# Attention scores from float32r operands in 32-row groups, with the operand slots and the row maxima sent by GpSimd

### Which function is being tuned?

```python
xq, xk, xv = (einsum('bsh,oh->bso', x, w).reshape(B, S, 16, 8) for w in (wq, wk, wv))
xq, xk = apply_rope(xq, cos, sin), apply_rope(xk, cos, sin)
scores = einsum('bqhd,bkhd->bhqk', xq, xk) / sqrt(8)
probs = softmax(scores, axis=-1)
out = einsum('bhqk,bkhd->bqhd', probs, xv).reshape(B, S, 128)
x = layernorm(x + einsum('bso,ho->bsh', out, wo))
x = layernorm(x + einsum('bsi,oi->bso', x, sign(ffn_weight)))
```

### What does the change do?

q and k are cut into two float32r parts instead of three bfloat16 ones, so three products of parts replace six, and a head has 32 rows (8 features times 4 kinds) instead of 64. Four heads stand in the four quarters of the rows; the two pairs of heads of a stage lie in opposite halves, and the halves swap from stage to stage. Scores run eight steps ahead instead of nine, so the scores and the shifted scores of one step lie in opposite halves. The high part sent is q or k itself and the low part is float32, both cast by the DMA that places them. So the placing, the gathers from HBM and the sending of the maxima move to GpSimd's queue; writes to HBM scratch stay on SyncE. The maxima are cut in two steps instead of four, and turned as float32 two steps ahead instead of three. The second batch's values, the joined weights and some projections move behind the first scores, and several filler matmuls go.

```diff
-TERMS_Q = [1, 2, 0, 0, 0, 1]
-TERMS_K = [0, 0, 0, 1, 2, 1]
+TERMS_Q = [0, 0, 1]
+TERMS_K = [0, 1, 0]
 TERMS = len(TERMS_Q)
+PARTS = 2
 
 
 HALF = P // 2
-ROW_KINDS = 8
+ROW_KINDS = 4
+HEAD_ROWS = HD * ROW_KINDS
+MAX_APART = HEAD_ROWS // PARTS
 MAX_KIND = TERMS
-MAXIMA = 2 * TILES
+MAX_ROWS = 2 * PARTS * TILES
 SPARE_STAGE = STAGES - 1
 
 
 
-LEAD = 9
-TURN = 3
-
-WARM, LIGHT_WARM, WARM_MORE, PAUSE = 11, 2, 2, 3
+LEAD = 8
+TURN = 2
+
+WARM, PAUSE = 9, 3
...
-HIGH, MIDDLE, LOW = 0, 1, 2
-PLACED_BY_SP, PLACED_BY_ACT, PLACED_BY_POOL = 6, 1, 5
-PLACED_STAGES, SECOND_BY_SP, SECOND_BY_POOL = 2, 9, 3
+HIGH, LOW = 0, 1
+PLACED, PLACED_STAGES = 6, 2
...
-MSPLIT_STEPS, NORM_STEPS = 4, 2
-SETUP_ALL = 10
+MSPLIT_STEPS, NORM_STEPS = 2, 2
+SETUP_ALL = 8
...
-SPREADS_AT = {9: [(0, 0), (1, 0)], 13: [(0, 1), (0, 2), (1, 1), (1, 2)]}
-SPARE_ROWS_AT = {1: 0, 5: 1}
+SPREADS_AT = {-2: [(0, 1, 0), (0, 1, 1)], 10: [(1, 0, 0), (1, 1, 0)], 14: [(1, 0, 1), (1, 1, 1)]}
+SPARE_ROWS_AT = {2: 0, 6: 1}
 
 
 W_ROUNDS, INPUT_ROUNDS = 3, TILES // 2 + 1
 ROUNDS = W_ROUNDS + INPUT_ROUNDS
-ROUNDS_AT = [-8, -7, -3]
-LATE_RAWS_AT = [-6, -5]
-
-
-FILLERS_AT = {-4: 1, -1: 1, 0: 2, 1: 2, 2: 2, 3: 2, 4: 2, 5: 2}
-
-ROPE_AT = [-9, -4]
-REST_AT = [-1, 7]
-LOW_AT = [9, 11]
-HIGH_AT = [-5, 6]
-MIDDLE_AT = [8, 9]
-
-GATHER_AT = {1: 2, 5: 3, 17: 4, 25: 5, 33: 6, 41: 7}
+JOIN_AT, ROUNDS_AT = -8, [-7, -6, -1]
+LATE_RAWS_AT = [-5, -4]
+LATE_VALUES_AT = -3
+
+
+FILLERS_AT = {0: 2, 1: 2, 2: 2, 3: 2, 4: 2, 5: 2}
+
+TURNS_AT = {-8: [(0, 0), (0, 1), (0, 2)], -1: [(1, 0)], 1: [(1, 1)], 5: [(1, 2)]}
+HIGH_AT = [-4, 8]
+LOW_AT = {7: 0, 11: 1}
+
+GATHER_AT = {3: 2, 13: 3, 19: 4, 27: 5, 35: 6, 43: 7}
...
-        qk_slot = sb("qk_slot", [P, STAGES, 2, PAIRS, SEQ], bf16)
+        qk_slot = sb("qk_slot", [P, STAGES, 2, SEQ], fp32r)
         v_slot = sb("v_slot", [P, V_SLOTS, TILES, GH, 32])
         neg_max = sb("neg_max", [P, 3, 2, TILES])
-        max_rest = sb("max_rest", [P, 2, TILES])
-        max_parts = sb("max_parts", [P, 2, ROW_KINDS, TILES], bf16)
-        max_t = sb("max_t", [ROW_KINDS * MAXIMA, 2, P], bf16)
+        max_parts = sb("max_parts", [P, 2, PARTS, TILES])
+        max_t = sb("max_t", [MAX_ROWS, 2, P])
...
-        def rows_of(h):
-            return slice(HALF * h, HALF * h + HALF)
+        def rows_of(m, u, h):
+
+            first = HALF * (u ^ m % 2) + HEAD_ROWS * h
+            return slice(first, first + HEAD_ROWS)
+
+        def max_rows_of(m, u):
+            first = HALF * (u ^ m % 2) + MAX_KIND
+            return slice(first, first + HALF - MAX_KIND, MAX_APART)
 
         def terms_of(side, part):
             return [term for term, n in enumerate((TERMS_Q, TERMS_K)[side]) if n == part]
 
-        def place(queue, m, side, part, done):
-
-            queue.wait_ge(part_ready[0][side][part], 1 if part == LOW and side == Q_SIDE else PIECES[0])
-            rows = slice(GH * HD * m, GH * HD * (m + 1))
-            for term in terms_of(side, part):
-                queue.dma_start(qk_slot[term:P:ROW_KINDS, m, side, :, :], parts[rows, 0, side, part, :]).then_inc(done, 16)
+        def part_of(b, side, part):
+            return (rope_r, rope_low)[part][:, b, side, :]
+
+        def wait_for_part(queue, b, side, part):
+            if part == HIGH:
+                queue.wait_ge(turned[b][side], PIECES[b])
+            else:
+                queue.wait_ge(low_ready[b][side], 1)
...
+            sp.wait_ge(table_cleared, 1)
+            sp.dma_start(table_rows[0:TABLE_ROWS, :], table.bitcast(bf16)).then_inc(table_in, 16)
+            sp.dma_start(wk[:, :, :], wk_t).then_inc(w_in[1], 16)
...
-                if (n := half_at(at, -TURN)) is not None:
-
-                    m, u = divmod(n, PAIRS)
-                    sp.wait_ge(maxima_read, n + 1)
-                    sp.dma_start(qk_slot[MAX_KIND:P:ROW_KINDS, m, 0, u, :].rearrange("p (t c) -> p t c", t=TILES),
-                                 max_t[:, n % 2, :]).then_inc(mrow_done[n % 2], 16)
-                if n == 0:
-                    for part in (HIGH, MIDDLE, LOW):
-                        spread(0, K_SIDE, part)
-                for side, part in SPREADS_AT.get(at, []):
-                    spread(1, side, part)
-                if at in GATHER_AT:
-                    gather(GATHER_AT[at])
+                if at in SPREADS_AT:
+                    sp.wait_ge(maxima_read, (at + TURN) // TILES + 1)
+                    for b, side, part in SPREADS_AT[at]:
+                        spread(b, side, part)
...
-                rows = rows_of(h)
-                pe.matmul(bank, qk_slot[rows, m, 1, u, P * c:P * c + P], qk_slot[rows, m, 0, u, :],
+                rows = rows_of(m, u, h)
+                pe.matmul(bank, qk_slot[rows, m, 1, P * c:P * c + P], qk_slot[rows, m, 0, :],
                           start=True, stop=True).then_inc(t_full, 1)
...
-                    if m == 0:
-                        pe.wait_ge(placed_by_pool, PLACED_BY_POOL * 16)
-                        pe.wait_ge(placed_by_act, PLACED_BY_ACT * 16)
-                    if m == 1:
-                        pe.wait_ge(second_by_pool, SECOND_BY_POOL * 16)
-                    pe.wait_ge(gather_done[m], (PLACED_BY_SP, SECOND_BY_SP, 2)[min(m, PLACED_STAGES)] * 16)
+                    pe.wait_ge(gather_done[m], (PLACED if m < PLACED_STAGES else 2) * 16)
                 for h in (1, 0):
-                    rows = rows_of(h)
-                    mm = pe.matmul(pair[:, h, :], qk_slot[rows, m, 0, u, P * c:P * c + P], qk_slot[rows, m, 1, u, :],
+                    rows = rows_of(m, u, h)
+                    mm = pe.matmul(pair[:, h, :], qk_slot[rows, m, 0, P * c:P * c + P], qk_slot[rows, m, 1, :],
                                    start=True, stop=True)
...
-                pe.transpose(bank[0:ROW_KINDS * MAXIMA, 0:P // 2].bitcast(bf16),
-                             max_parts[:, :, :, :].rearrange("p h a t -> p (h a t)"), ident_b[:, :]).then_inc(maxima_full, 1)
+                pe.transpose(bank[0:MAX_ROWS, 0:P], max_parts[:, :, :, :].rearrange("p h a t -> p (h a t)"), ident[:, :]) \
+                    .then_inc(maxima_full, 1)
...
-            light(LIGHT_WARM, 7)
             pe.wait_ge(table_in, 16)
             for swapped in range(2):
                 pe.matmul(banks[:, 3 + swapped, :], table_rows[:, SEQ + P * swapped:SEQ + P * swapped + P], table_rows[:, 0:SEQ],
                           start=True, stop=True).then_inc(table_full, 1)
-            warm_up(WARM_MORE)
             pe.wait_ge(x_in[0], 16)
             pe.wait_ge(w_in[Q_SIDE], 16)
             for swapped in range(2):
                 for n in range(PIECES[0]):
                     pe.matmul(projected(Q_SIDE, swapped, n)[0], wq[:, swapped, :], x_all[:, 0, piece(0, n)],
                               start=True, stop=True).then_inc(qk_full, 1)
-            light(PAUSE - 1, 7)
             pe.wait_ge(w_in[K_SIDE], 16)
             pe.wait_ge(table_read, 2)
             for swapped in range(2):
                 pe.matmul(banks[:, 2 + swapped, :], wk[:, swapped, :], x_all[:, 0, :], start=True, stop=True).then_inc(qk_full, 1)
-            pe.wait_ge(x_in[1], 16)
+            light(PAUSE, 7)
             pe.wait_ge(qk_read, 2 * PIECES[0])
+            join_weights(0)
             pe.wait_ge(w_in[2], 16)
-            join_weights(0)
-            join_weights(1)
-            light(PAUSE, 0)
             pe.wait_ge(qk_read, 3 * PIECES[0])
             values(0)
             light(PAUSE, 0)
+            join_weights(1)
+            pe.wait_ge(x_in[1], 16)
             raw_projection(0)
             light(PAUSE, 0)
-            join_weights(2)
             raw_projection(1)
-            pe.wait_ge(qk_read, 4 * PIECES[0])
-            values(1)
-            light(2, 0)
...
             def high(b, side):
                 for n in range(PIECES[b]):
                     act.wait_ge(turned[b][side], n + 1)
-                    act.copy(parts[:, b, side, HIGH, piece(b, n)], rope_r[:, b, side, piece(b, n)]).then_inc(part_ready[b][side][HIGH], 1)
-
-            def middle(b, side):
-                for n in range(PIECES[b]):
-                    act.wait_ge(rest_ready[b][side], n + 1)
-                    act.copy(parts[:, b, side, MIDDLE, piece(b, n)], rope_rest[:, side, piece(b, n)]) \
-                        .then_inc(part_ready[b][side][MIDDLE], 1)
+                    act.copy(rope_high[:, b, side, piece(b, n)].bitcast(fp32r), rope_r[:, b, side, piece(b, n)]) \
+                        .then_inc(high_ready[b][side], 1)
 
             def round_read(n):
...
-            def minus_high(side):
-                for n in range(PIECES[0]):
-                    dve.wait_ge(part_ready[0][side][HIGH], n + 1)
-                    dve.tensor_tensor(rope_rest[:, side, piece(0, n)], rope_r[:, 0, side, piece(0, n)],
-                                      parts[:, 0, side, HIGH, piece(0, n)], ALU.subtract).then_inc(rest_ready[0][side], 1)
-
             def low(side):
```

(135 more changed lines are left out.)

75 lines of the change are left out of this document (31 added, 44 removed).

### What does the profiler show before the change?

One profiled execution on the slowest core, in us unless ns is written; L12 is line 12 of the kernel. 1 busy time (PEld: TensorE's weight loads), 2 busy tenths in 40 slices (PEclk: granted clock), 3 DMA queues, 4 the chain that ended last, 5 costly groups with the idle time before them and its releaser, 6 DMA issues.

```text
span 120.9 us, 2425 instructions; the slowest of 8 cores (119.5 to 120.9 us)
## 1 busy us (share of the span) xinstructions
PE 113.2 (94%) x870; PEld 38.9 (32%) x870; DVE 93.8 (78%) x115; ACT 88.2 (73%) x185; POOL 42.0 (35%) x117
## 2 busy tenths in 40 slices
PE   6999899999999999998999999899999989999940
PEld 2254535523222232222322223322322232332530
DVE  6328953999999999998999999899899890350350
ACT  4032553353899999998899999889999888883451
POOL 1081799989620933310302112031030221006030
PEclk9999999999999999999999999999999999999997
DMA  3860144833865665942006006003200000000202
GB/s 89 216 234 0 43 98 109 220 57 116 157 168 148 213 179 119 238 110 76 7 5 170 14 5 167 14 5 104 75 5 11 3 5 5 1 5 0 87 0 87
DMA packets 10156, 10.18 MB, mean 84 GB/s; under 512 B 2300, under 2 KB 7712, under 8 KB 10144
## 3 DMA queue, kind: packets, MB, share of 16 engines
q1 hardware_dynamic: 9552, 9.46, 29.9%
q0 software_dynamic: 256, 0.26, 0.9%
q10 hardware_dynamic: 336, 0.30, 0.8%
HBM read 4.25 MB, written 4.72 MB: 74 GB/s over the span
## 4 chain that ended last, share of the span: by engine, by line
PE 83%; ACT 8%; DVE 5%; issue 1%; POOLq 1%; POOL 0%
PE banks L526 21%; PE banks L486 16%; PE banks L506 10%; PE banks L560 6%; PE banks L536 6%; ACT probs L750 5%; PE banks L603 4%; PE banks L619 4%; PE banks L614 3%; DVE neg_max L882 3%; PE banks L599 2%; PE banks L543 2%; PE banks L607 2%; PE banks L640 2%; PE banks L551 1%; PE banks L634 1%
## 5 line engine op out<-in xcount | busy, mean ns | idle before, releaser
L882 DVE TENSOR_REDUCE neg_max<-banks 128x2 f32<-128x1024 f32 x64 | 74.5, 1220 | 2.4 <-PE banks L506 2.2
L750 ACT ACTIVATE probs<-banks 128x512 f32<-128x512 f32 x128 | 68.4, 597 | 6.1 <-PE banks L486 4.1
L486 PE MATMUL banks<-qk_slot 64*128 64x512 bf16 x128 | 38.3, 382 | 1.3 <-ACT probs L750 1.3
L506 PE MATMUL banks<-qk_slot 64*128 64x512 bf16 x128 | 35.6, 382 | 0.3 <-DVE neg_max L882 0.2
L526 PE MATMUL banks<-probs,v_slot 128*32 128x256 f32 x400 | 31.3, 390 | 0.0
L1021 POOL CAST max_parts<-neg_max 128x8 bf16<-128x8 f32 x16 | 3.0, 189 | 48.6 <-DVE neg_max L882 48.5
L486 PEld LDWEIGHTS banks<-qk_slot 64*128 64x128 bf16 x128 | 8.7, 93 | 26.9 <-ACT probs L750 18.1
L526 PEld LDWEIGHTS banks<-probs,v_slot 128*32 128x32 f32 x400 | 8.2, 108 | 17.1 <-issue 9.7
L506 PEld LDWEIGHTS banks<-qk_slot 64*128 64x128 bf16 x128 | 6.8, 93 | 4.1 <-DVE neg_max L882 3.1
L536 PE MATMUL banks<-probs,v_slot 128*32 128x512 f32 x56 | 7.0, 601 | 0.0
L603 PE MATMUL banks<-warm 128*128 128x512 bf16 x13 | 5.5, 594 | 0.9 <-POOL warm L962 0.9
(11 more groups left out here) (95 smaller groups left out, 107.6 us busy)
## 6 DMA issues: line engine op xcount, KB each, us to landing
qk_slot<-qk_scr SPq DMA_DIRECT2D x12, 256.0 KB, 3.8
qk_scr<-parts SPq DMA_DIRECT2D x4, 384.0 KB, 4.4
qk_scr<-qk_slot SPq DMA_DIRECT2D x4, 256.0 KB, 4.2
qk_scr<-parts SPq DMA_DIRECT2D x4, 256.0 KB, 4.2
x_all<-x_t SPq DMA_DIRECT2D x2, 256.0 KB, 4.1
qk_scr<-parts SPq DMA_DIRECT2D x4, 128.0 KB, 3.9
qk_slot<-parts SPq DMA_DIRECT2D x15, 32.0 KB, 1.9
qk_slot<-parts POOLq DMA_DIRECT2D x8, 32.0 KB, 1.9
```

The costliest lines, as they stand in the source:

```text
L486: pe.matmul(bank, qk_slot[rows, m, 1, u, P * c:P * c + P], qk_slot[rows, m, 0, u, :], start=True, stop=True).then_inc(t_full, 1)
L506: mm = pe.matmul(pair[:, h, :], qk_slot[rows, m, 0, u, P * c:P * c + P], qk_slot[rows, m, 1, u, :], start=True, stop=True)
L750: act.activation(probs[:, m % 2, c, u, h, :], next(shifted_banks), ACT.Exp, scale=SCALE).then_inc(p_ready, 1)
L882: dve.tensor_reduce(neg_max[:, n % 3, :, c], score_pair(step), AX.X, ALU.max, negate=True).then_inc(s_read, 1)
```

### What were the times without the change?

| | |
|---|---|
| time, median of 3 runs | 122.78 us (122.54 to 124.33) |
| the profiled execution's own time | 122.74 us |
| span of its slowest core | 120.9 us (all cores 119.5 to 120.9) |
| TensorE matmul busy | 113.2 us (94%) |
| VectorE busy | 93.8 us (78%) |
| ScalarE busy | 88.2 us (73%) |
| GpSimd busy | 42.0 us (35%) |
| chain that ended last | PE 83%, ACT 8%, DVE 5% |

### Faster or slower?

The changed kernel takes 150.68 us (149.57 to 157.57), the kernel before 122.72 us: a ratio of 1.22, interval 1.207 to 1.236. It is slower by 28 us, and the prediction of 119.0 us lies on the other side. Executions of one kernel differ with the clock that the cores of a die are granted, so a median stands with its range, and where it matters the fastest execution stands beside it.

The account below looks back on a forecast made before the run. It took VectorE, at 1.17 us a step, with TensorE close at 1.11, to bound the middle, so gains had to come from the ends: 122.8 - 0.5 (middle) - 2.7 (front) - 0.8 (tail) + 0.2 (waits) = 119.0 us, range 116.2 to 123.5.

Parts of the forecast that it names:

- 0.2 us for all waits: Added to the sum: 0.2 us lost to waits on the late gather of stage 3, or on the maxima.
- What bounds the middle: Middle: VectorE's 1.17 us a step against TensorE's 1.11, so only about 1 us to give back, 0.5 counted.
- TensorE's saving of 0.2 us a step: Middle: four row groups together save TensorE some 0.2 us a step, if float32r streams as fast as bfloat16.
- The shorter lead of the maxima: Middle, rival: 2.9 us against two steps; unbuffered, fifteen halves cost 9 us less gains, ending near 127; no separate chance.
- 1.9 us for a landing: Landing time of 1.9 us, counted for stage 0's placing transfers and in the maxima's 2.9 us.
- The front: Before the first reduction: fewer placing transfers and one splitting round less start VectorE about 2.7 us earlier.
- The tail: After the last maxima: eight shifted steps instead of nine, same chunks of values, about 0.8 us saved.

### Why was the prediction wrong?

**The main cause.** TensorE lost its clock and twice stood still. The prediction's sum had no term for either: it kept every engine's pace as it was and put 0.2 us for all waits. The changed kernel's profile grants TensorE 0.81 from 10 us on and for 10 to 31 us of this, by core, 0.50, where the kernel before has 1.00 up to its last matmul. The 28.2 us of the slowest core can be divided by cores of other runs; this is an estimate, as they ran on different chips, and it takes the slowest core of each kind.

- 9.5 us stay at full clock and with no halt over 1.7 us: three cores take 129.5 to 130.4 us with the old fillers back and no scratch writes in the loop, against 119.5 to 120.9 before. The parts below on the matmuls and on the maxima say what they are.
- 6.3 us come with 0.81: 136.4 and 136.7 us for two cores at 0.81 to the end, without such writes and without the fillers.
- 12.4 us come with the halts and with 0.50: 149.1 us in the slowest core of the changed kernel.

So some 19 of the 28 us are clock and halts, and some 10 are lost without them too. In the kernel before TensorE needed 1.11 us of a step and VectorE 1.17, so there was little room: at 0.81 the 1.11 us become 1.37 and TensorE is the limit. In the changed kernel VectorE waits 23.0 us for TensorE, where it waited 2.2. Two parts of the change bring it. First, it took away fillers, among them light ones of 32 rows, around the dense projections of q and k. The same fillers taken out of the kernel before, with nothing else changed, brought 0.81 at 10 us to one die in the profiled execution, which then took 132.5 to 133.0 us against 118.9 to 121.3 on the other, and to two to six cores in each of the other four: 134.8 us in all. On another chip this edit gave 123.4 us at full clock. Secondly, it brought two halts of TensorE of 2.3 to 3.1 us in each core, and after them the clock is 0.50 for 3 to 17 us. With both removed (the old fillers put back, no scratch writes in the loop, so that the second batch reads the first one's rows) no core was granted 0.81, neither long halt was left, and the kernel took 138.9 us where the changed one took 155.4 on the same chip (138.3 and 148.8 in the fastest executions). The halts do not explain all of the half clock. In the slowest core of the changed kernel 17 of its 31 us at 0.50 came with no halt ahead, and in the kernel without scratch writes one core stood at 0.50 from 19.5 to 43 us, 24.00 of 24.00 us busy.

The Trainium skill, "TensorE: Matmul & The Clock Gate", in the section "Seeing it yourself", tells of a peak-current limit that takes a whole die to 13/16 of the clock, 0.81, when three or more of its cores run dense matmuls. The level agrees with the 0.81 here. The whole die does not: in one execution of the kernel before without fillers, cores 2 to 5 were at 0.82 and the other four at 0.99.

**What bounds the middle: right, and not followed through.** The prediction read that VectorE's 1.17 us a step was the limit, with TensorE at 1.11, and so that the middle could give back only 1 us. It did not ask what happens if TensorE gets slower. Instead of giving back 0.5 us, the middle grew from 78.1 to 102.9 us. With 5% between two engines, the price of a slower clock had to be a rival.

**TensorE's saving of 0.2 us a step: mis-sized.** It rested on float32r as fast as bfloat16, which no row showed, and on four row groups at once. Four float32r matmuls that start together at full clock take 0.42 to 0.43 us, where four bfloat16 ones on two row groups took 0.54: a saving of 0.11. A float32r weight load takes 0.18 us against 0.09, and it stands ahead of the group. The streaming is not at half rate: the four took 0.49 us at 0.81 and 0.73 at 0.50, where half rate alone would take 0.53 and 0.86. When ScalarE releases a bank late, as in each step that also turns maxima, the fourth matmul starts 0.45 us after the others and the group costs 0.87 us. Four steps so take 4.95 us (70.34 to 75.29) instead of 4.67 to 4.73, about 4 us over the sixteen fours. Scores read as bfloat16 views of the same rows, which halves the load, gave 141.3 us on a chip at 0.81; between cores with the same 10 us of half clock that is 5 to 7 us less than in the changed kernel.

The Trainium skill, in the same page's section "Weight-path perf modes — Fast Weight Load (FWL) and DoubleRow", says that the fast weight load is on for 128 columns of any type but FP32. The loads of 0.18 and 0.09 us fit it if float32r counts as FP32 here, which no run tells apart.

**The shorter lead of the maxima: the rival that the prediction named and set aside.** It priced turning, copying and landing at 2.9 us against two steps and counted on VectorE's two buffered pairs to absorb the missing 0.6 us. They do not: at 4.95 us for four steps against VectorE's 4.68, TensorE has nothing in hand to fill them again. At full clock and without scratch writes, TensorE waited eight times for maxima, 6.4 us in all. A wait of 1.27 us reached VectorE as 1.01 us. The rival's price for these waits, 9 us, was of the size of the 6.4 measured. With this and the slower groups of matmuls the middle at full clock is 89.7 us instead of 78.1.

**A transfer that was first in its queue.** The prediction took 1.9 us for a landing, the median of a quiet time. It did not see that the maxima leave SyncE's queue, where they stood ahead of the scratch writes, and now share the DMA engines with writes released by the same event. The landing took up to 4.3 us instead of 2.7, and two halts of TensorE came of it. With no such writes in the loop the longest was 2.8 to 3.3 us by core, and both halts were gone. That was the start of most half clock: the cores of the changed kernel had 10 to 31 us at 0.50 (median 24), and those without the writes 0 to 7 us (median 3), with two exceptions of 10 and 24. Writes held back until the maxima sent before them had landed did not cure it: the longest landings were 3.0 to 5.4 us, and TensorE halted beside later maxima instead.

**The front: right.** The first reduction came at 17.0 us instead of 20.7, 3.7 us sooner where 2.7 was forecast. But with the fillers put back it came at 17.9 us in the core read at full clock, so some 0.9 us of this was bought with the fillers, and they cost the clock.

**The tail: wrong.** It was to be 0.8 us shorter with a lead of eight. At full clock it took 22.4 us against 22.1, so the lead gave nothing, and at 0.50 and 0.81 it took 29.2 in the slowest core and 24.9 in six of the others, which were at 0.81.

Still open: which filler prevents 0.81, why one of the chips grants 1.0 without them, what brings 0.50 without a halt, and what sets how long it lasts. With the scratch writes held back its sum went from 7 to 31 us by core. The change also took away fillers behind the projections and at two steps of the lead; they were never put back, and much of the half clock without a halt begins near there, at about 18 us. A lead of three steps for the maxima, and maxima sent again from SyncE's queue, were not tried either.

### What carries over to other kernels?

Where TensorE and another engine are within a few per cent, price a change also at a lower granted clock: a filler that computes nothing may be what holds the clock, as it was on one chip here, and a halt of 3 us costs the slower steps after it as well as itself. When a small transfer on the path moves to another queue, look for what was behind it in the old queue, as it will now be beside it. A buffer hides a latency only if the engine that feeds it can catch up: here TensorE needed 4.95 us for four steps where VectorE needs 4.68, and a wait of 1.27 us came through as 1.01.

### What did the hardware show beyond that?

- The granted clock of 0.81 came with the projections of the front, at 10 us, and stayed to the end of the kernel, some 120 us later, with a bfloat16 body as with a float32r one. The float32r body by itself ran at 1.00.
- The same kernel was granted different clocks on different chips: without the fillers, 123.4 us on one and 134.8 us on another.
- After a halt TensorE can stay at 0.50 for 15 us while its records are gapless (15.00 us busy of 15.00), and without any idle time over 0.9 us ahead it once stood there for 24 us (24.00 busy of 24.00).
- In the float32r body 0.81 costs about half of what it costs in the bfloat16 one: some 6 us (136.4 to 136.7 against 129.5 to 130.4) beside some 12 (132.5 to 133.0 against 118.9 to 121.3). Why was not tested.
